# Value/output weight product of a perceiver block: three fp32r passes on split weights in place of plain fp32

### Which function is being tuned?

```python
x = x + xattn(layernorm(x), ctx)       # top-32 cross attention on 512 context rows per sequence
x = x + wave_attn(layernorm(x))        # 16 heads, convolution along the tokens, gates
x = x + ternary_ffn(layernorm(x))      # 512 -> 2048 -> 512

def xattn(query, mem, Wq, bq, Wk, bk, Wv, bv, Wo, bo):
    scores = (query @ Wq.T + bq) @ (mem @ Wk.T + bk).T / sqrt(512)
    attn = softmax(top32(scores))
    return (attn @ (mem @ Wv.T + bv)) @ Wo.T + bo
```

### What does the change do?

The value and output weights are split into a high part (rounded to fp32r, by ScalarE) and a low part (the rest, by GpSimd). The high parts are put in the first halves of `xt_hi` and `xt_lo`, the low parts in the place of the raw weights. The product runs through `three`, which makes low times high, high times low and high times high. GpSimd's new work stands ahead of its residual additions (`attn_bias`). The semaphores of five small bias loads are merged into one.

```diff
-        (w1t, w2t), (wvraw, woraw) = region(
+        (w1t, w2t), (wvraw, woraw), (wv_low, wo_low) = region(
             [("w1t", [P, DC, FF], I8), ("w2t", [P, FC, D], I8)],
-            [("wvraw", [P, DC, D], F32), ("woraw", [P, DC, D], F32)])
+            [("wvraw", [P, DC, D], F32), ("woraw", [P, DC, D], F32)],
+            [("wv_low", [P, DC, D], F32R), ("wo_low", [P, DC, D], F32R)])
...
+        wo_high, wv_high = xt_hi[:, :, half(0)], xt_lo[:, :, half(0)]
...
+            pool.wait_ge(wvo_high_ok, 1)
+            pool.wait_ge(sums_ok, 2 * DC)
+            pool.tensor_tensor(wo_low[:, :, :], woraw[:, :, :], f(wo_high), ALU.subtract).then_inc(wvo_low_ok, 1)
+            pool.wait_ge(wvo_high_ok, 2)
+            pool.tensor_tensor(wv_low[:, :, :], wvraw[:, :, :], f(wv_high), ALU.subtract).then_inc(wvo_low_ok, 1)
             pool.wait_ge(ctok_ok, 1)
             for t in range(NT):
                 attn_bias(t)
...
             q_part(4)
+            act.wait_ge(wo_in, 16)
+            act.activation(wo_high, woraw[:, :, :], ACT.Copy).then_inc(wvo_high_ok, 1)
             q_part(5)
+            act.wait_ge(wv_in, 16)
+            act.activation(wv_high, wvraw[:, :, :], ACT.Copy).then_inc(wvo_high_ok, 1)
             q_part(6)
             q_part(7)
...
                     if d == 0:
-                        pe.wait_ge(wo_in, 16)
-                        pe.wait_ge(wv_in, 16)
+                        pe.wait_ge(wvo_low_ok, 2)
                         pe.wait_ge(norm_ok, 1)
...
                 for v in vs:
-                    ins = pe.matmul(wvo_bank(d)[:, :], wvraw[:, v, token(d)], woraw[:, v, :], start=(v == 0),
-                                    stop=(v == DC - 1))
+                    ins = three(wvo_bank(d)[:, :], wv_high[:, v, token(d)], wv_low[:, v, token(d)], wo_high[:, v, :],
+                                wo_low[:, v, :], v == 0, v == DC - 1)
```

More of the change, by code:

```diff
@@ L163, in perceiver_kernel @@
         bank = [st.enter_context(nc.psum_tensor(f"bank{n}", [P, 512], F32)) for n in range(8)]
-        small_in, tables_in, bo_in, wo_in, wv_in = map(sem, ("small_in", "tables_in", "bo_in", "wo_in", "wv_in"))
+        small_in, bias_in, bo_in, wo_in, wv_in = map(sem, ("small_in", "bias_in", "bo_in", "wo_in", "wv_in"))
+        wvo_high_ok, wvo_low_ok = sem("wvo_high_ok"), sem("wvo_low_ok")
         wst_in = [sem(f"wst_in{n}") for n in range(3)]
@@ L172, in perceiver_kernel @@
         raw_in = [sem(f"raw_in{n}") for n in range(2)]
-        kvb_in, wout_in, bout_in, b2_in, stored = map(sem, ("kvb_in", "wout_in", "bout_in", "b2_in", "stored"))
+        wout_in, b2_in, stored = map(sem, ("wout_in", "b2_in", "stored"))
         wg_in = [sem(f"wg_in{n}") for n in range(4)]
@@ L375, in _ @@
             ctx_load(3)
-            sp.dma_start(b1c[:, :], small[1]).then_inc(tables_in, 16)
-            sp.dma_start(bqg[:, :, :], small[2]).then_inc(tables_in, 16)
+            sp.dma_start(b1c[:, :], small[1]).then_inc(bias_in, 16)
+            sp.dma_start(bqg[:, :, :], small[2]).then_inc(bias_in, 16)
             for i in range(2, NT):
@@ L403, in _ @@
                 sp.dma_start(wg_tile(n), rows(wgT[n])).then_inc(wg_in[n], 16)
-            sp.dma_start(bkb[:, :], bg[0].partition_broadcast(P)).then_inc(kvb_in, 16)
-            sp.dma_start(bvb[:, :], bg[1].partition_broadcast(P)).then_inc(kvb_in, 16)
-            sp.dma_start(bias_o[:, :], bout.partition_broadcast(P)).then_inc(bout_in, 16)
+            sp.dma_start(bkb[:, :], bg[0].partition_broadcast(P)).then_inc(bias_in, 16)
+            sp.dma_start(bvb[:, :], bg[1].partition_broadcast(P)).then_inc(bias_in, 16)
+            sp.dma_start(bias_o[:, :], bout.partition_broadcast(P)).then_inc(bias_in, 16)
             for k in range(2 * DC):
@@ L511, in _ @@
             pool.wait_ge(toe_zero, 4)
-            pool.wait_ge(bout_in, 16)
+            pool.wait_ge(bias_in, 80)
             for t in range(NT):
@@ L749, in _ @@
             act.wait_ge(wg_lo_ok[3], DC)
-            act.wait_ge(tables_in, 32)
+            act.wait_ge(bias_in, 80)
             for n in range(2 * DC):
@@ L1153, in _ @@
             ln2_stats(7)
-            dve.wait_ge(kvb_in, 32)
+            dve.wait_ge(bias_in, 80)
             dve.wait_ge(att_ps, NT)
```

### Where does the old version spend its time?

How to read it: one execution, slowest core, us unless ns; L and a number is a source line. 1 busy time by engine, 2 the same in 40 slices (tenths; PEclk the granted TensorE clock), 3 DMA queues, 4 the chain that set the end, 5 groups by cost and what they waited for, 6 DMA issues and landing times.

```text
span 434.3 us, 5440 instructions
## 1 busy us (share of the span) xinstructions
PE 420.5 (97%) x1917; PEld 298.7 (69%) x1917; DVE 267.0 (61%) x544; ACT 185.8 (43%) x281; POOL 109.1 (25%) x163
## 2 busy tenths in 40 slices
PE   6999998999999999989999999999999999999996
PEld 2587634454655547568888888877888888888884
DVE  3988666778898889488654636558743333522224
ACT  2653333443456446359764684555421111111110
POOL 3500350000000020000039013342256633333330
PEclk9999999999999999999999999999999999999999
DMA  7999394899999580528529850300000000200002
GB/s 214 391 230 217 140 193 130 186 221 235 249 241 204 198 322 30 193 94 295 193 49 323 307 193 26 97 0 2 0 2 1 0 2 0 97 2 1 2 0 97
DMA packets 60122, 58.34 MB, mean 134 GB/s; under 512 B 39488, under 2 KB 39488, under 8 KB 59072
## 3 DMA queue, kind: packets, MB, share of 16 engines
q1 hardware_dynamic: 60096, 58.00, 47.3%
HBM read 55.88 MB, written 2.11 MB: 134 GB/s over the span
## 4 chain that ended last, share of the span: by engine, by line
PE 93%; DVE 3%; ACT 1%; issue 1%; DMA 1%; DVEq 0%; SPq 0%; ACTq 0%
PE bank L1283 12%; PE bank L1284 12%; PE bank L1285 12%; PE bank L1699 7%; PE bank L1476 7%; PE bank L1697 7%; PE bank L1683 6%; PE bank L1684 6%; PE bank L1490 6%; PE bank L1290 4%; PE bank L1298 4%; PE bank L1459 3%; PE bank L1397 3%; PE bank L1653 1%; DMA wkraw<-wk 1%
## 5 line engine op out<-in xcount | busy, mean ns | idle before, releaser
L828 ACT ACTIVATE g<-bank,b1c 128x512 f32<-128x512 f32 x32 | 22.0, 688 | 92.0 <-PE bank L1699 92.0
L1263 DVE CAST g_hi<-g 128x512 fp32r<-128x512 f32 x32 | 13.9, 435 | 74.7 <-ACT g L828 74.6
L1697 PE MATMUL bank<-xt_lo,w1s 128*128 128x512 f32 x128 | 50.8, 397 | 0.0
L1699 PE MATMUL bank<-xt_hi,w1s 128*128 128x512 f32 x128 | 50.7, 396 | 0.0
L1683 PE MATMUL bank<-w2s,g_lo 128*128 128x512 f32 x128 | 50.3, 393 | 0.2 <-DVE g_lo L1265 0.2
L1684 PE MATMUL bank<-w2s,g_hi 128*128 128x512 f32 x128 | 50.0, 391 | 0.0
L484 POOL TENSOR_TENSOR ln_rs<-ln_ve,neg_half 128x1 f32<-128x1 f32 x24 | 14.8, 618 | 137.3 <-DVE ln_ve L857 136.9
L531 POOL TENSOR_SCALAR w2s<-w2t 128x512 fp32r<-128x512 int8 x32 | 19.6, 614 | 66.3 <-PE bank L1684 66.3
L553 ACT ACTIVATE xn<-resid,ln_nb,ln_rs 128x512 f32<-128x512 f32 x24 | 19.3, 813 | 27.5 <-POOL ln_nb L486 27.5
L1476 PE MATMUL bank<-mt,qT 128*64 128x512 f32 x128 | 31.0, 605 | 0.0
L1683 PEld LDWEIGHTS bank<-w2s,g_lo 128*128 128x128 f32 x128 | 24.0, 188 | 6.1 <-issue 0.6
(11 more groups left out here) (238 smaller groups left out, 967.6 us busy)
## 6 DMA issues: line engine op xcount, KB each, us to landing
ctx<-ctx SPq DMA_DIRECT2D x10, 1024.0 KB, 8.2
ctxr<-ctx SPq DMA_DIRECT2D x32, 256.0 KB, 5.8
wst<-w1T SPq DMA_DIRECT2D x8, 1024.0 KB, 5.9
ctxr<-ctx SPq DMA_DIRECT2D x6, 1024.0 KB, 8.1
wst<-w2T SPq DMA_DIRECT2D x5, 1024.0 KB, 5.3
wgraw<-wgT SPq DMA_DIRECT2D x4, 1024.0 KB, 5.6
resid<-x SPq DMA_DIRECT2D x4, 512.0 KB, 6.4
wst_a<-w2T SPq DMA_DIRECT2D x2, 1024.0 KB, 5.4
```

The source lines that it names most:

```text
L828: act.activation(g32[:, n % 2, :], bank[n % 2][:, :], ACT.Gelu, bias=b1c[:, n % FC:n % FC + 1], scale=1.0).then_inc(gelu_ok, 1)
L1697: pe.matmul(bank[n % 2][:, :], w1s[:, n % 2, d, :], xt_lo[:, d, half(n // FC)], start=(d == 0), stop=False)
L1699: ins = pe.matmul(bank[n % 2][:, :], w1s[:, n % 2, d, :], xt_hi[:, d, half(n // FC)], start=False, stop=(d == DC - 1))
```

### What were the times without the change?

| what | value |
|---|---|
| time, median of three runs | 436.06 us |
| the profiled execution: its own time | 436.07 us |
| the profiled execution: span in the trace | 434.3 us |
| TensorE busy (share of the span) | 420.5 us (97%) |
| VectorE busy | 267.0 us (61%) |
| ScalarE busy | 185.8 us (43%) |
| GpSimd busy | 109.1 us (25%) |
| TensorE's share of the chain that ended last | 93% |
| granted clock of TensorE, mean | 0.998 |

### What did the forecast say?

The prediction took TensorE as the bound, busy for 97% of the span; replacing 14.34 us of plain matmuls by 11.0 to 11.5 us of passes gains about 3.0 us, all on the path, giving 433.0 us, range 431.8 to 434.9.

### Faster or slower?

Run time went up by 1.0%.

The changed kernel takes 440.14 us (median of six runs, 439.44 to 441.50), against 435.44 us for the kernel before in the same comparison (435.26 to 436.41). The ratio is 1.0105, with a 95% interval from 1.0092 to 1.0118: 1% slower, where 0.7% faster was forecast.

What follows compares the result with a forecast made beforehand.

Steps and rivals of the forecast that it cites:

- 48 fp32r passes in place of 32 plain records: Value/output product on TensorE: 14.34 us of plain records become 11.0 to 11.5 us, saving 2.8 to 3.3 us, say 3.0.
- the added work lies beside TensorE: Before the product: two ScalarE copies, 1.92 us each, and two GpSimd subtractions ending near 52.9 us, 1.1 us before its first matmul.
- the shift lasts to the end: Later stages are gated by TensorE and VectorE themselves, so the gain of about 3.0 us should last to the kernel's end.
- The way to the other side: At the product's start: low parts end past 57.5 us, the wait eats the gain, near 437 us; slower given 0.05.
- a price for GpSimd: The two subtractions before the product were priced as eight 128x512 GpSimd additions, 9.88 us in all.

### Why was the prediction wrong?

The main cause of the slowdown: GpSimd's two new subtractions, 4.6 us each, held VectorE operations with two SBUF inputs until they ended (4.47 us for one that takes 0.29), and TensorE waited 5.0 us for one of them, the absolute values that go into the normalisation of the attention kernel. Its clock then stood at half for about 3 us, which cost 1.7 us more. The faster product gave back only 2.7 us.

- *That TensorE is the bound there and that 48 fp32r passes in place of 32 plain records save 2.8 to 3.3 us, all on the path.* Nearly right in size: 14.36 us became 11.64 us, 2.7 us. The sum priced every pass at 0.23 or 0.24 us; the first of each of the three stretches advances by 0.43, while the 0.45 us for a record already held such starts. One reading was off: behind the last stretch the chain runs through ScalarE and VectorE, and TensorE waits 1.4 us for them, but it does so before and after alike. The gain shows by itself where the subtractions are left out (433.32 us against 435.73) and where VectorE's order is changed so that nothing meets them (432.86 us).
- *That the added work lies beside TensorE.* This is the step that failed. The forecast looked for GpSimd's time on one path only, from the low parts to the product's first matmul, and there the estimate was sound: the low parts were foreseen at 52.9 us, the product's first matmul at 54.06 us; they were done at 51.32 us, and the product began at 60.05 us. It asked whether VectorE would slow GpSimd, not whether GpSimd would hold VectorE, and VectorE had work in that very stretch that TensorE's next matmul needed. With the split work kept and the product put back to plain fp32 the kernel took 442.44 us against 435.73: the work said to lie beside TensorE costs 6.7 us, about the wait of 5.0 and the clock's 1.7.
- *That the shift lasts to the end.* Right, with the other sign: 3.34 us late at the first turned probabilities, 3.4 us at the end.
- *The way to the other side: low parts that run late and make the product wait.* It blamed the right GpSimd work and the wrong wait: the product never waited for the low parts. Its time, near 437 us, was 3 us short of the 440.14 measured.
- *The clock* had no place in the sum. In the trace it fell to 0.50 after a wait of 5.0 us, and with each subtraction cut in four after one of 2.1 us. That kernel takes 437.24 us, still 0.3% slower than the one before (ratio 1.0031, 1.0021 to 1.0040).

Two runs show the mechanism, one by the size of an instruction and one by order. With each subtraction cut into four pieces the held operations lasted 1.0 to 1.4 us instead of up to 4.5, though GpSimd was busy for longer (10.1 us instead of 9.25). With the three operations on the kernel tables (`klag`, `habs` and its absolute value) moved ahead of the subtractions, and nothing left out, the kernel took 432.86 us, where 435.73 less the product's 2.72 us gives 433.0, and inside the range of the forecast (431.8 to 434.9).

The warning stood in the trace before the change. There GpSimd adds the output bias late in the span, and VectorE's two-input and small operations lengthen under it; timeline of the kernel before:

```profile
224.66 0.69 DVE L1182 TENSOR_TENSOR xn<-xn,v_raw 128x512 f32<-128x512 f32 x1
...
227.52 1.80 DVE L1189 SCALAR_TENSOR_TENSOR qfT<-xn,qfT 128x512 f32<-128x512 f32 x1 [0.77 <-ACT xn L762]
...
237.03 1.06 DVE L1034 TENSOR_SCALAR winv<-winv 128x2 f32<-128x2 f32 x1
```

```profile
227.48 11.84 POOL L514 TENSOR_TENSOR resid<-resid,bias_o 128x512 f32<-128x512 f32 x8
```

A two-input operation of a shape that takes 0.69 us (line L1189 itself does so at 241.71 us, after the additions) takes 1.80 us as they begin and 0.78 to 0.97 us the four other times under them. One with a single input, two elements wide, takes 1.06 us. The forecast used the mean of these very additions as a price for GpSimd and didn't ask who stood in their way.

The Trainium skill, in "SBUF — State Buffer", section "Who interferes with whom", says that a VectorE instruction with two SBUF inputs contends with a GpSimd instruction that reads SBUF, and that one with at most one SBUF input, outside the two-port modes, doesn't. This case's traces agree: 4.47 us against 0.29 for two SBUF inputs, 0.69 in both cases with one input from a bank.

### What carries over to other kernels?

Before work is given to an idle GpSimd, list VectorE's operations in that stretch that read two SBUF operands (a short `tensor_scalar` with one was held too), follow what waits for them, and count each as lasting to the end of the GpSimd instruction that it meets. If one is on the path, run it ahead of the GpSimd instruction or after it; cutting the instruction into pieces shortens the hold and doesn't remove it. A gap on TensorE costs more than its length where the granted clock falls behind it.

### What did the runs show of the hardware?

- How long an operation is held depends on what is left of GpSimd's running instruction: a 128x16 product that came with 1.79 us of a 4.6 us subtraction left took 1.82 us, and an absolute value of 128x128 that came with 4.32 us left took 4.47 us. An operation that came just as one subtraction gave way to the next ran in 0.28 us.
- Not only two-input operations were held. With each subtraction in four pieces, a `tensor_scalar` on 128x16 with one SBUF tensor took 0.75 us instead of 0.175, while the reciprocal behind it kept its 0.25 us under the same pieces.
- TensorE's granted clock was 0.50 (1.2 GHz) from 50 to 52 us after a wait of 2.1 us, with the subtractions in pieces, and 0.50 from 52 to 54 us after one of 5.0 us, with them whole; the passes then came 0.43 us apart instead of 0.23. From the start of the norms to the first turned context this cost 1.6 us (4.61 less 3.03) and 1.7 us: about the same for a short wait as for a long one.
